# The feed-forward down product with weights standing and tokens streaming, and another order of VectorE's norms in the batch loop

## The chip, the cores and the metric

One NeuronCore of a Trainium2 chip runs the whole program. The metric is the device time of one execution in microseconds (us). Three executions of the kernel before took 1644.08, 1648.54 and 1649.66 us, so the median is 1648.54 us. Matrix products run on TensorE (PE; its weight loads are PEld), elementwise work on VectorE (DVE), ScalarE (ACT) and GpSimd (POOL).

## The reference, cut to what matters

The model has two layers over 32 sequences (B) of 164 tokens (T: 36 image patches and 128 text tokens), width D = 192. A sequence is held as two half tiles of 82 tokens (HT).

```python
h = concatenate([patchify(x) @ W + b + pos_embed, txt])        # (32, 164, 192)
h = h + attn0(layernorm(h))       # 6 heads of 32, with an anchor term
h = h + ffn0(layernorm(h))        # gelu(xn @ in_weight + bias) @ out_weight, hidden 768
h = h + attn1(layernorm(h))       # 12 heads of 16, causal
h = h + moe(layernorm(h))         # top 2 of 8 experts, capacity slots
```

The change sits in `ffn0`: the product of the 768 hidden values of each token with `out_weight` (768 x 192), in float32.

## The kernel before, in words

The program has two parts. In the first, a **batch loop** runs over the 32 sequences as a software pipeline: body i works on sequence i for the first attention, on i - 1 for the feed-forward, on i - 2 and i - 3 for the second attention, and on i + 1 for the next first norm and its q, k and v. Bodies 4 to 29 are one hardware loop, the others are written out; `runs(i, lag)` (line 80) says which parts a body has. Then a second part routes the tokens, moves them to expert slots and runs the experts; the change doesn't touch it, except that SyncE loads the first expert's weights after the last `ffn` rows are added (line 629).

Each engine has its own program, in the order in which body's lines stand (TensorE from line 772, VectorE from 1141, ScalarE from 1305, GpSimd from 661), and meets the others only at semaphores. Nothing plans this order: it is written by hand, and a waiting instruction holds up all that is queued behind it on its engine. Products land in eight PSUM banks; the list `USES` (line 71) gives, in TensorE's order, each product's name, its lag and its bank. `free(name)` (line 775) makes TensorE wait until the bank's product before this one has been copied out (semaphore `taken`), and `need` and `have` (lines 356, 360) wait for `full` and `taken`. So `probs1T_0` in bank 3 waits for `v1` of the body before to be taken, and `probs1T_1` in bank 4 for `x3T`.

The lines that matter around the change, in the order of one body:

- **TensorE:** `proj1` (883), the late scores `scores1_late(0)` (818, 822), `weigh0` (856), then **`ffn`** (961 to 968): for each of the two half tiles, 6 products with the hidden values as the stationary operand (128 x 82) and `out_weight` (192 columns) streaming, summed in bank 6. Then `proj0` (883), which needs VectorE's copy of `att0`; the turn `x4T` (721), `scores1_late(1)`, q0, v0, v1 and k0 (729 to 748), the turn `x3T` (721), `logits` (1010), which needs bank 6 back from ScalarE's copy of q0; in the next body `scores0(0)` (794), `probs1(0)` and `probs1(1)` (844), q1 and k1 (729, 736), `probs1(2)` and `(3)` (844), `scores0(1)` (794), `probs1(4)` and `(5)` (844).
- **ScalarE:** the gelus (1334), `exps1(1)` (1301: six exponentials, each released by a maximum of VectorE's `top1(1)`), the copy of `x4T` (1275), `exps1(2)` (1301), the copies of q0 (1345) and v0.
- **VectorE:** `norm_apply(3)` (1055), `top1(1)` (1083), the copy of `att0` (1214), `invert1(1)` (1093), `add_rows("ffn")` (1062) with the third norm's `norm_stats` and `norm_var` (1040, 1046, 1049), `add_rows("proj0")` with the second norm's, `top1(2)` (1083), `norm_apply(2)` and `norm_apply(1)` (1055), `take_k0` (1132), the copy of v1 (1240), of x3T (1247), `invert1(2)` (1093), the logits (1256); in the next body `top0(0)` (1070), the copy of `probs1T_1` (1109), `norm_apply(0)` (1055), q1 twice (1166), k1 (1172), the copy of `probs1T_3` (1109), `top0(1)` (1070), that of `probs1T_5`, `invert0(0)` (1088) and `over_sum0(0)` (1098). In these names the norms are counted from 0: norm 1 is the second norm, norm 2 the third.
- **GpSimd:** divides probability rows by their sums (`over_sum`, 652 and 657), and turns a variance into 1/sqrt (`inv_std`, 644), which `norm_apply` waits for. Its order is `over_sum1(2)`, `inv_std(2)`, `inv_std(1)`, `over_sum1(3)`, `over_sum1(4)` and `(5)`, and, in the next body, the addition of the projection's bias to `h` (669) and `over_sum0(1)` and `(3)`.

Of the kernel before, what the change touches and what calls it, by code (L numbers as in the profile page):

```python
# [62 lines left out]
C_RESET = C_REV + E  # L63
C_BASE = C_RESET + 1024
C_HALF = C_BASE + 128
C_ROW = C_HALF + 8
C_ALL = C_ROW + 8


# [7 lines left out]
PLACE = {name: n for n, (name, _, _) in enumerate(USES)}  # L77

# [12 lines left out]
def program(nc, patchesT, txt, tok_w, tok_bias, tok_b, wq, wk, wv, wo, anchor_w, anchors, lam,  # L91
# [8 lines left out]
    def sb(name, shape, dt=F32):  # L100
        return nc.alloc_sbuf_tensor(name, shape, dt)
# [10 lines left out]
    h_by_batch = h[:, :, :].rearrange("p (b t) d -> p b t d", t=2)  # L112
    ident = con[:, C_IDENT:C_IDENT + 128]
    ones = con[:, C_ONES:C_ONES + 128]
    mask_bf = sb("mask_bf", [HT, 4 * HT], BF16)
    ident_bf = sb("ident_bf", [HT, HT], BF16)
    logits = sb("logits", [HT, NT, E])
# [68 lines left out]
    var_eps = [cut(HT, 2) for _ in range(4)]  # L186
    rstd = [cut(HT, 2) for _ in range(4)]
    hid = cut(128, FM, T)
    batch_end = cur[0]

    patches = cut(128, PK, B * NPATCH)
# [379 lines left out]
    with nc.Block() as blk:  # L571
# [131 lines left out]
        def _(pe):  # L703
# [68 lines left out]
            def body(i):  # L772
# [185 lines left out]
                if runs(i, 0):  # L958
                    weigh0()
                if runs(i, 1):  # L960
                    b = free("ffn")
                    have(pe, "hid_a", at)
                    have(pe, "hid_b", at)
                    for t in range(2):
                        for m in range(FM):
                            op = mm(b[0:HT, t * D:(t + 1) * D], hid[:, m, t * HT:(t + 1) * HT],  # L966
                                    ffn_out_s[:, m, :], start=(m == 0), stop=(m == FM - 1))
                    op.then_inc(full["ffn"], 1)
                if runs(i, 0):
                    have(pe, "att0", at)  # L970
                    project("proj0", att0, wo_s)
                if runs(i, 3):
                    wait(pe, x_made[3], at(-2))
                    turn("x4T", x4, free("x4T"))
# [43 lines left out]
        def _(dve):  # L1018
# [122 lines left out]
            def body(i):  # L1141
# [33 lines left out]
                if runs(i, 3):  # L1175
                    take_probs("probs1T_3", p1T_unit(3), probs_bank("probs1T_3"), at)
                if runs(i, 0):
                    top0(1, at)
                if runs(i, 3):
                    take_probs("probs1T_5", p1T_unit(5), probs_bank("probs1T_5"), at)  # L1180
                if runs(i, 0):
                    invert0(0, at)
                    over_sum0(0, at)
                if isinstance(i, int) and i == B:
                    route_end(dve, [bank_of("probs1T_5")], 0, 1, 0, 0)
# [37 lines left out]
                    norm_var(2, stats_made[2], at(0), at(0))  # L1223
                if runs(i, 0):
                    add_rows("proj0", i, at)
                    norm_stats(1, i, stats_made[1])
                    norm_var(1, stats_made[1], at(1), at(1))
                if runs(i, 2):
                    top1(2, at)
                if runs(i, 1):  # L1230
                    norm_apply(2, i - 1, at(0))
                if runs(i, 0):
                    norm_apply(1, i, at(1))
                if runs(i, -1):
                    need(dve, "k0", at)
                    take_k0(bank_of("k0"))
                if runs(i, 2):
                    need(dve, "v1", at)
                    mine = "p (j two d) -> p j two d"
                    V.tensor_tensor(  # L1240
                        v1.rearrange("p t (j two) d -> p (t j) (two d)", two=2).rearrange(
                            "p j (q d) -> p j q d", d=HD1)[:, :, 0:4:3, :],
                        bank_of("v1")[0:HT, 0:2 * D].rearrange(mine, two=2, d=HD1),
                        v_bias_s.rearrange(mine, two=2, d=HD1), ALU.add).then_inc(taken["v1"], 1)
# [23 lines left out]
        @blk.scalar  # L1268
        def _(act):
            A = nc.scalar.activation  # L1270
            act.wait_ge(consts_in, CONSTS)

            def take(name, dst, src, at):
                need(act, name, at)
                A(dst, src, ACT.Copy).then_inc(taken[name], 1)  # L1275

            def first(name, dst, src, scale=1.0):
                act.wait_ge(full[name], 1)
                A(dst, src, ACT.Copy, scale=scale).then_inc(taken[name], 1)

            first("x1T", x1T.rearrange("p c t -> p (c t)"), bank_of("x1T_first")[:, 0:2 * T])
            first("q0", q0.rearrange("p m t -> p (m t)"), bank[0][0:DH, 0:2 * T], scale=HD0 ** -0.5)
            first("v0", v0.rearrange("p t d -> p (t d)"), bank[2][0:HT, 0:2 * D])

            def exps0(t, at):

                for r in range(3):
                    wait(act, nmax0_made[t], at(r + 1, 3))
                    for m in range(2):
                        hd = 3 * m + r  # L1290
                        op = A(p0[:, t, hd, :], bank[r][0:HT, m * T:(m + 1) * T], ACT.Exp,  # L1291
                               bias=nmax0[:, t, hd:hd + 1], accum_out=sum0[:, t, hd:hd + 1])
                    op.then_inc(taken[f"scores0_{t}"], 1)

            def exps1(g, at):
                t, dst, w = (0, p1a, HT) if g == 0 else (1, p1b, T)
                for r in range(3):
                    wait(act, nmax1_made[g], at(r - 5, 3))
                    for n, (m, odd) in enumerate(((0, 0), (0, 1), (1, 0), (1, 1)) if g == 0 else ((g - 1, 0), (g - 1, 1))):
                        hd = 6 * m + 2 * r + odd  # L1300
                        op = A(dst[:, hd, :], bank[r][0:HT, n * w:(n + 1) * w], ACT.Exp,  # L1301
                               bias=nmax1[:, t, hd:hd + 1], accum_out=sum1[:, t, hd:hd + 1])
                    op.then_inc(taken[f"scores1_{g}"], 1)

            def body(i):
                at = counter(act, i, (-5, -4, -3, 1, 2, 3))
                if runs(i, 3):
                    take("probs1T_0", p1T_unit(0), probs_bank("probs1T_0"), at)
                if runs(i, 0):
                    exps0(0, at)  # L1310
                if runs(i, 3):
                    take("probs1T_2", p1T_unit(2), probs_bank("probs1T_2"), at)
                    take("probs1T_4", p1T_unit(4), probs_bank("probs1T_4"), at)
                if runs(i, 0):
                    exps0(1, at)
                if runs(i, 1):
                    take("x2T", x2T.rearrange("p c t -> p (c t)"), bank_of("x2T")[:, 0:2 * T], at)
                if runs(i, -1):
                    take("x1T", x1T.rearrange("p c t -> p (c t)"), bank_of("x1T")[:, 0:2 * T], at)
                if runs(i, 3):  # L1320
                    take("att1", att1, bank_of("att1")[0:DH, 0:2 * T], at)
                if runs(i, 0):
                    take("probs0T_0", p0T_unit(0), p0_bank("probs0T_0"), at)
                    take("probs0T_1", p0T_unit(1), p0_bank("probs0T_1"), at)
                if runs(i, 2):
                    exps1(0, at)
                if isinstance(i, int) and i == 1:
                    act.wait_ge(weights_in, 16 * N_WEIGHTS)
                if runs(i, 1):
                    for half, name in enumerate(("hid_a", "hid_b")):  # L1330
                        need(act, name, at)
                        for j in range(3):
                            m = 3 * half + j
                            op = A(hid[:, m, :], bank_of(name)[:, j * T:(j + 1) * T], ACT.Gelu,  # L1334
                                   bias=ffn_bias_s[:, m:m + 1])
                        op.then_inc(taken[name], 1)
                if runs(i, 2):
                    exps1(1, at)
                if runs(i, 3):
                    take("x4T", x4T.rearrange("p c t -> p (c t)"), bank_of("x4T")[:, 0:2 * T], at)  # L1340
                if runs(i, 2):
                    exps1(2, at)
                if runs(i, -1):
                    need(act, "q0", at)
                    A(q0.rearrange("p m t -> p (m t)"), bank_of("q0")[0:DH, 0:2 * T], ACT.Copy,
                      scale=HD0 ** -0.5).then_inc(taken["q0"], 1)
                    take("v0", v0.rearrange("p t d -> p (t d)"), bank_of("v0")[0:HT, 0:2 * D], at)
                if isinstance(i, int) and i == B - 1:
                    route_exps(act, 0, 1, 0)

            batch_loop(act, body)


# [290 lines left out]
def constants():  # L1644
# [13 lines left out]
    c[:, C_BASE:C_BASE + 128] = np.repeat(np.arange(G) * GROUP_SLOTS, TOPK * GT)  # L1658
    c[:, C_HALF:C_HALF + 8] = -0.5
    c[:, C_ROW:C_ROW + GT] = (GT * (G - 1) + np.arange(GT))[None, :] * HT + p[:, None]  # L1660
    return c


# [62 lines left out]
```

## Time and profile before

| | us |
|---|---|
| median of three executions | 1648.54 |
| the profiled execution | 1645.41 |
| its span, first to last instruction | 1643.6 |
| busy: TensorE, its weight loads | 1547.8, 1351.9 |
| busy: VectorE, ScalarE, GpSimd | 868.6, 870.9, 775.3 |

The profile is one execution. A busy share is an average over a batch loop of some 1,000 us and an expert part of some 550 us that have different limits, so it is read by stretches. A line of the timeline merges instructions of one line that follow each other on an engine: start, length of the whole, engine, line, operation, shapes, count, and in brackets the engine's idle time before it with what ended it. A float32 product is recorded as two matmul instructions, a transpose as one.

### The profile page before, as it was taken

The numbers are of one execution on the slowest core, as the hardware profiler recorded it, in microseconds if no ns is written. First come the engines' busy times: TensorE is split into PE (matmuls) and PEld (weight loads), VectorE is DVE, ScalarE is ACT, GpSimd is POOL, SyncE is SP. The second block draws the span as 40 slices with busy tenths as digits, with TensorE's granted clock in tenths as the row PEclk, the third lists the DMA queues.
The fourth block names the chain that finished last, engine by engine and source line by source line (L and its number), as shares of the span: only waits on it lengthen the run. The fifth ranks groups of instructions, "written<-read, shape, count | busy, mean of one in ns | idle before, by whom it ended". The sixth has DMA issues, their size and how long they took to land. (4 is left out here: it accounts for less than half of the span.)

```text
span 1643.6 us, 39931 instructions
## 1 busy us (share of the span) xinstructions
PE 1547.8 (94%) x14640; PEld 1351.9 (82%) x14640; DVE 868.6 (53%) x2546; ACT 870.9 (53%) x3307; POOL 775.3 (47%) x692
## 2 busy tenths in 40 slices
PE   7799999999999999999999997779788999999996
PEld 6678888888888888888888886668778999999996
DVE  2377787777777777777777867543120212210101
ACT  1367677677677677677676773412222232233332
POOL 0134434444343433434444442505676877876456
PEclk9689999999999999999999997769898999999998
DMA  9995000000000000000000000264232333333322
GB/s 254 174 206 173 1 0 0 0 0 0 0 0 0 0 0 0 0 0 0 0 0 0 0 2 1 56 183 129 66 72 69 94 73 79 88 78 82 88 49 42
DMA packets 102296, 84.67 MB, mean 52 GB/s; under 512 B 33775, under 2 KB 96197, under 8 KB 102244
## 3 DMA queue, kind: packets, MB, share of 16 engines
q1 hardware_dynamic: 62668, 58.34, 14.5%
q0 software_dynamic: 33024, 16.67, 5.5%
q10 hardware_dynamic: 6552, 8.95, 1.7%
q8 instruction: 34, 0.56, 0.1%
q14 instruction: 18, 0.15, 0.0%
HBM read 39.92 MB, written 42.95 MB: 50 GB/s over the span
## 5 line engine op out<-in xcount | busy, mean ns | idle before, releaser
L1301 ACT ACTIVATE arena<-bank,arena 82x82 f32<-82x82 f32 (+1 forms) x768 | 263.7, 359 | 117.2 <-DVE arena L1083 117.2
L657 POOL TENSOR_TENSOR arena<-arena 82x492 f32<-82x492 f32 x180 | 178.4, 1004 | 241.2 <-DVE arena L1093 241.2
L1509 PE MATMUL bank<-arena 128*104 128x192 f32 x1536 | 265.2, 330 | 0.0
L1509 PEld LDWEIGHTS bank<-arena 128*104 128x104 f32 x1536 | 245.4, 170 | 15.8 <-issue 15.8
L1275 ACT ACTIVATE arena<-bank 82x492 f32<-82x492 f32 (+1 forms) x318 | 151.0, 525 | 178.3 <-PE bank L844 107.2
L1489 PE MATMUL bank<-arena 128*128 128x208 f32 (+1 forms) x1536 | 235.7, 354 | 0.0
L1489 PEld LDWEIGHTS bank<-arena 128*128 128x128 f32 (+1 forms) x1536 | 204.0, 193 | 17.0 <-issue 16.6
L644 POOL TENSOR_TENSOR arena<-arena,con 82x2 f32<-82x2 f32 x128 | 89.1, 696 | 258.2 <-DVE arena L1049 258.2
L544 POOL DMA_INDIRECT slots_in<-arena,to_slot_g x128 | 181.0, 1414 | 50.9 <-issue 49.9
L1426 POOL DMA_INDIRECT arena<-slots_out,from_slot_g x112 | 164.5, 1469 | 40.7 <-issue 37.9
L1553 DVE SCALAR_TENSOR_TENSOR arena<-arena,h 82x192 f32<-82x192 f32 x56 | 19.8, 412 | 281.0 <-DMA arena<-slots_out,from_slot_g 281.0
L652 POOL TENSOR_TENSOR arena<-arena 82x492 f32<-82x492 f32 x64 | 92.6, 1463 | 155.7 <-DVE arena L1088 155.7
L1590 ACT ACTIVATE arena<-bank 128x416 f32<-128x416 f32 (+1 forms) x256 | 89.5, 437 | 130.3 <-PE bank L1489 130.3
L1301 ACT ACTIVATION_READ_ACCUMULATOR arena<-bank,arena 82x1 f32 x768 | 155.6, 203 | 0.0
L729 PE MATMUL bank<-arena 128*96 128x164 f32 (+1 forms) x896 | 154.7, 314 | 0.0
L1291 ACT ACTIVATE arena<-bank,arena 82x164 f32<-82x164 f32 x384 | 144.7, 392 | 8.3 <-DVE arena L1070 8.3
L1083 DVE TENSOR_REDUCE arena<-bank 82x2 f32<-82x328 f32 (+1 forms) x288 | 125.0, 487 | 44.4 <-PE bank L809 41.2
L966 PE MATMUL bank<-arena 128*82 128x192 f32 x768 | 132.7, 330 | 3.3 <-ACT arena L1334 3.0
L729 PEld LDWEIGHTS bank<-arena 128*96 128x96 f32 (+1 forms) x896 | 131.7, 182 | 1.1 <-issue 0.5
L966 PEld LDWEIGHTS bank<-arena 128*82 128x82 f32 x768 | 115.2, 153 | 20.4 <-issue 9.2
L1608 ACT ACTIVATE arena<-bank 104x384 f32<-104x384 f32 x56 | 27.4, 490 | 171.7 <-PE bank L1509 171.7
L844 PE MATMUL bank<-con,arena 82*82 82x82 f32 x1152 | 106.9, 244 | 7.5 <-DVE arena L1109 7.2
(127 smaller groups left out, 2574.0 us busy)
## 6 DMA issues: line engine op xcount, KB each, us to landing
slots_in<-arena SPq DMA_DIRECT2D x1, 10088.0 KB, 65.7
arena<-slots_in SPq DMA_DIRECT2D x64, 157.6 KB
slots_out<-arena SPq DMA_DIRECT2D x1, 9984.0 KB, 92.1
slots_out<-arena ACTq DMA_DIRECT2D x56, 156.0 KB
arena<-in_wi SPq DMA_DIRECT2D x16, 384.0 KB, 5.9
arena<-in_wo_moe SPq DMA_DIRECT2D x8, 576.0 KB, 8.0
out<-arena SPq DMA_DIRECT2D x14, 240.0 KB
arena<-in_patchesT SPq DMA_DIRECT2D x2, 1296.0 KB, 11.2
```

The costliest lines, as they stand in the source:

```text
L544: nc.gpsimd.indirect_dma_start(out=slots_in, out_offset=bass.IndirectOffsetOnAxis(ap=to_slot_g[:, n:n + 1], axis=0), in_=xg[:, n % GT, :], ...
L657: op = P.tensor_tensor(rows, rows, inv, ALU.mult)
L729: mm(b[0:wide, m * T:(m + 1) * T], w[:, 1 - half, col + m * wide:col + (m + 1) * wide], xT[:, 1 - half, :], start=(m == 0), stop=False)
L844: op = tr(b[0:HT, j * HT:(j + 1) * HT], src, ident[0:HT, 0:HT])
L966: op = mm(b[0:HT, t * D:(t + 1) * D], hid[:, m, t * HT:(t + 1) * HT], ffn_out_s[:, m, :], start=(m == 0), stop=(m == FM - 1))
L1083: V.tensor_reduce(o, s, AX.X, ALU.max, negate=True).then_inc(nmax1_made[g], 1)
L1275: A(dst, src, ACT.Copy).then_inc(taken[name], 1)
L1291: op = A(p0[:, t, hd, :], bank[r][0:HT, m * T:(m + 1) * T], ACT.Exp, bias=nmax0[:, t, hd:hd + 1], accum_out=sum0[:, t, hd:hd + 1])
L1301: op = A(dst[:, hd, :], bank[r][0:HT, n * w:(n + 1) * w], ACT.Exp, bias=nmax1[:, t, hd:hd + 1], accum_out=sum1[:, t, hd:hd + 1])
L1426: P.indirect_dma_start(out=yg[:, n, :], out_offset=None, in_=slots_out, in_offset=bass.IndirectOffsetOnAxis(ap=from_slot_g[:, n:n + 1], ax ...
L1489: return mm(hid_banks[b][:, k * SLOTS:(k + 1) * SLOTS], wi_s[e][rows, c, m * 128:(m + 1) * 128], xinT[e % 2][rows, c, :], start=start, sto ...
L1509: op = mm(y_banks[e % 2][0:CT, t * D:(t + 1) * D], hidT[e % 2][:, m, t * CT:(t + 1) * CT], wo_moe_s[e][:, m, :], start=(m == 0), stop=(m = ...
```

## The change

- TensorE: the down product is turned. `ffnT` (bank 6) sums six products with `out_weight`'s first 128 columns as the stationary operand (128 x 128) and all 164 tokens of the hidden values streaming. The last 64 columns are done in three pairs of products with a stationary operand of 128 x 64 each, one in the array's columns 0 to 63 (hidden blocks 0 to 2), one in 64 to 127 (blocks 3 to 5), which leaves two part sums on different partitions. ScalarE copies both to `ffT`, after `exps1(1)`. After `proj0`, TensorE turns the 128 columns back (a transpose of 128 x 82 for each half tile) and multiplies the part sums with a constant `stacked` (two 64 x 64 identities, one on the other), which turns and adds them, into `ffn`, now in bank 4. VectorE's `add_rows("ffn")` is as before.
- VectorE: `invert0(0)` goes ahead of `top0(1)`. The second norm's statistics and variance go behind `top1(2)` and `norm_apply(2)`, and `norm_apply(1)` behind `take_k0`.
- The constants grow by 64 columns; GpSimd's and SyncE's programs stay as they are.

```diff
+C_STACK = C_HALF + 8
...
-        + [("scores1_1", 2, 0), ("att0", 0, 5), ("ffn", 1, 6), ("proj0", 0, 7), ("x4T", 3, 5)]
+        + [("scores1_1", 2, 0), ("att0", 0, 5), ("ffnT", 1, 6), ("proj0", 0, 7), ("ffn", 1, 4), ("x4T", 3, 5)]
...
+    stacked = con[:, C_STACK:C_STACK + 64]
...
+    ffT = cut(128, 2 * T)
...
                 if runs(i, 1):
-                    b = free("ffn")
+                    b = free("ffnT")
                     have(pe, "hid_a", at)
-                    have(pe, "hid_b", at)
-                    for t in range(2):
-                        for m in range(FM):
-                            op = mm(b[0:HT, t * D:(t + 1) * D], hid[:, m, t * HT:(t + 1) * HT],
-                                    ffn_out_s[:, m, :], start=(m == 0), stop=(m == FM - 1))
-                    op.then_inc(full["ffn"], 1)
+                    for m in range(FM):
+                        if m == 3:
+                            have(pe, "hid_b", at)
+                        mm(b[:, 0:T], ffn_out_s[:, m, 0:128], hid[:, m, :], start=(m == 0), stop=False)
+                    for m in range(3):
+                        for half in range(2):
+                            op = mm(b[64 * half:64 * half + 64, T:2 * T], ffn_out_s[:, m + 3 * half, 128:D],
+                                    hid[:, m + 3 * half, :], start=False, stop=(m == 2))
+                    op.then_inc(full["ffnT"], 1)
                 if runs(i, 0):
                     have(pe, "att0", at)
                     project("proj0", att0, wo_s)
+                if runs(i, 1):
+                    have(pe, "ffnT", at)
+                    b = free("ffn")
+                    for t in range(2):
+                        tr(b[0:HT, t * D:t * D + 128], ffT[:, t * HT:(t + 1) * HT], ident)
+                        op = mm(b[0:HT, t * D + 128:(t + 1) * D], ffT[:, T + t * HT:T + (t + 1) * HT], stacked,
+                                start=True, stop=True)
+                    op.then_inc(full["ffn"], 1)
...
                 if runs(i, 0):
+                    invert0(0, at)
                     top0(1, at)
                 if runs(i, 3):
                     take_probs("probs1T_5", p1T_unit(5), probs_bank("probs1T_5"), at)
                 if runs(i, 0):
-                    invert0(0, at)
                     over_sum0(0, at)
...
                 if runs(i, 0):
                     add_rows("proj0", i, at)
-                    norm_stats(1, i, stats_made[1])
-                    norm_var(1, stats_made[1], at(1), at(1))
                 if runs(i, 2):
                     top1(2, at)
                 if runs(i, 1):
                     norm_apply(2, i - 1, at(0))
                 if runs(i, 0):
-                    norm_apply(1, i, at(1))
+                    norm_stats(1, i, stats_made[1])
+                    norm_var(1, stats_made[1], at(1), at(1))
                 if runs(i, -1):
                     need(dve, "k0", at)
                     take_k0(bank_of("k0"))
+                if runs(i, 0):
+                    norm_apply(1, i, at(1))
...
                 if runs(i, 2):
                     exps1(1, at)
+                if runs(i, 1):
+                    take("ffnT", ffT, bank_of("ffnT")[:, 0:2 * T], at)
                 if runs(i, 3):
                     take("x4T", x4T.rearrange("p c t -> p (c t)"), bank_of("x4T")[:, 0:2 * T], at)
...
+    c[p, C_STACK + p % 64] = 1.0
```

## Rows read from the trace of the kernel before

**Rows 1.** Busy time in stretches; columns: stretch, length, engines' busy (instructions), clock, DMA.

```profile
200.00:900.00 700.00, 696.62 (x8037) 592.21 (x8036) 531.86 (x1520) 512.00 (x2099) 285.38 (x300) 1.00 0.00 0
...
402.00:432.38 30.38, 30.23 (x351) 25.69 (x350) 23.11 (x66) 22.22 (x91) 12.41 (x13) 1.00 0.00 0
```

**Rows 2.** Timeline of TensorE over one body, from the second projection on.

```profile
402.93 1.87 PE L729 MATMUL bank<-arena 128*128 128x164 f32 x12
404.74 1.11 PE L736 MATMUL bank<-arena 64*128 64x164 f32 x12
405.77 1.53 PE L883 MATMUL bank<-arena 96*82 96x192 f32 x8
...
409.62 4.10 PE L966 MATMUL bank<-arena 128*82 128x192 f32 x24
413.56 1.47 PE L883 MATMUL bank<-arena 96*82 96x192 f32 x8
414.86 0.45 PE L721 MATMUL bank<-con,arena 82*128 82x82 f32 x4
...
420.76 0.72 PE L1010 MATMUL bank<-arena 128*82 128x8 f32 x8
422.17 1.05 PE L844 MATMUL bank<-con,arena 82*82 82x82 f32 x12
423.06 1.29 PE L729 MATMUL bank<-arena 128*96 128x164 f32 x8
...
426.72 1.09 PE L844 MATMUL bank<-con,arena 82*82 82x82 f32 x12
```

**Rows 3.** Timeline of ScalarE: the end of two groups of exponentials, and a copy.

```profile
413.44 0.21 ACT L1301 ACTIVATION_READ_ACCUMULATOR arena<-bank,arena 82x1 f32 x1
...
420.08 0.21 ACT L1301 ACTIVATION_READ_ACCUMULATOR arena<-bank,arena 82x1 f32 x1
420.17 0.44 ACT L1345 ACTIVATE arena<-bank 96x328 f32<-96x328 f32 x1
```

**Rows 4.** Timeline of VectorE over the same body.

```profile
411.98 0.48 DVE L1214 COPY arena<-bank 96x328 f32<-96x328 f32 x1
...
413.88 0.55 DVE L1062 TENSOR_TENSOR h<-bank,h 82x384 f32 x1
...
415.67 0.55 DVE L1062 TENSOR_TENSOR h<-bank,h 82x384 f32 x1
416.32 0.62 DVE L1040 BATCH_NORM_STATS2 arena<-h 82x6 f32 x2
...
417.40 1.30 DVE L1083 TENSOR_REDUCE arena<-bank 82x2 f32<-82x328 f32 x3
418.62 1.60 DVE L1055 TENSOR_SCALAR arena<-h,arena 82x192 f32 x4
420.14 0.48 DVE L1132 TENSOR_TENSOR arena<-bank,arena 96x328 f32<-96x328 f32 x1
420.55 0.54 DVE L1240 TENSOR_TENSOR arena<-bank,arena 82x384 f32<-82x384 f32 x1
421.01 0.48 DVE L1247 COPY arena<-bank 128x328 f32<-128x328 f32 x1
...
422.26 1.31 DVE L1070 TENSOR_REDUCE arena<-bank 82x2 f32<-82x328 f32 x3 [0.45 <-PE bank L794]
...
425.13 1.02 DVE L1166 SCALAR_TENSOR_TENSOR arena<-bank,con,arena 96x328 f32<-96x328 f32 x2 [0.26 <-PE bank L736]
```

**Rows 5.** Durations (minimum/median/maximum, ns) of the norms' application on VectorE, 418.0 to 421.0.

```profile
L1055 DVE TENSOR_SCALAR arena<-h,arena x4: 365/366/729, 418.6 to 419.9; 82x192 f32 x4
```

**Rows 6.** Timeline of GpSimd over the same body.

```profile
417.56 0.69 POOL L644 TENSOR_TENSOR arena<-arena,con 82x2 f32<-82x2 f32 x1 [1.09 <-DVE arena L1049]
418.23 1.01 POOL L657 TENSOR_TENSOR arena<-arena 82x492 f32<-82x492 f32 x1
421.67 1.97 POOL L657 TENSOR_TENSOR arena<-arena 82x492 f32<-82x492 f32 x2 [2.44 <-DVE arena L1093]
423.60 0.86 POOL L669 TENSOR_TENSOR h<-h,arena 82x384 f32 x1
```

More of the change, by code:

```diff
@@ L65 @@
 C_HALF = C_BASE + 128
-C_ROW = C_HALF + 8
+C_STACK = C_HALF + 8
+C_ROW = C_STACK + 64
 C_ALL = C_ROW + 8
```

## The prediction

> **What bounds the kernel now.** First the table of stretches. Between 200 and 900 us TensorE is busy for 696.62 of 700 us at the full clock, and one body takes 30.38 us, of which TensorE works 30.23 and VectorE 23.11 [rows 1]. So it looks as if whatever TensorE saves per body is won. But TensorE's share tells only that it seldom waits; whether it can run ahead depends on how much later than needed the other engines are not. So I read, second, one body on each engine [rows 2, 3, 4, 6], and looked for idle time in brackets. VectorE has none from 413.88, where it adds the `ffn` rows, to 422.26, where it idles 0.45 us before `top0(0)`; then again 0.26 us before 425.13 [rows 4]. So in these 11 us VectorE has 0.71 us to spare, and most of the change acts there. Who waits for it: `probs1(0)` of the next body needs v1 taken, and v1's copy ends at 421.09 [rows 4] where `probs1(0)` starts at 422.17 [rows 2]: about 1 us to spare.
>
> Third, the norms' application. Four instructions, minimum 365 ns and median 366, but one took 729 [rows 5]. It is the first of the group at 418.62, and GpSimd's division ran from 418.23 to 419.24 [rows 4, 6]: the application finished 0.11 us after GpSimd did. VectorE's instruction was held until GpSimd's was over.
>
> **TensorE's terms.** Removed: 24 matmul instructions, from 409.62 to `proj0` at 413.56, 3.94 us [rows 2]. Added, first, 12 instructions with 128x128 weights and 164 columns: the same form took 402.93 to 404.74, 1.81 us [rows 2]. Second, three pairs on half the array's columns. The nearest rows are six products on half the array's rows, 64*128, that overlap in pairs: 404.74 to 405.77, 1.03 us [rows 2]. I take 1.03; without overlap it would be the 1.81 of the full form, and I see nothing by which it could be under 1.03. Third, the way back: two transposes of 128 columns and two products of 64. A transpose of 82 columns comes every 0.074 us (12 from 422.17 to 423.06), so 128 columns 0.11; instructions of 8 columns take 0.72 us for 8, of which the last one's way out is some 0.2, so 0.07 each, which I take for 64 columns too [rows 2]. 2 x 0.11 + 4 x 0.07 = 0.50 us; at most double. Sum: 1.81 + 1.03 + 0.50 = 3.34 against 3.94, 0.60 us saved per body, if nobody waits.
>
> An instruction of 192 columns takes 3.94 / 24 = 0.164 us, one of 164 columns so 0.140; 12 are 1.68, and 0.13 of the 1.81 passes as the array goes over to the form with half the rows. The Trainium skill, "TensorEngine Tiling (Array Packing)", Key Properties, says that a change of tiling mode drains the engine; the turned product adds a mode, 128x64, to the stream, and with free changes the saving would be near 0.9 instead of 0.60.
>
> **The way of the `ffn` rows.** ScalarE's last read of `exps1(1)` starts at 413.44; its next instruction can start 0.09 later, as from 420.08 to 420.17 [rows 3]. So the copy of `ffnT` starts at 413.53, although TensorE has it ready near 412.6 (409.62 + 1.81 + 1.03, and a block's last result is out some 0.16 after the next block's start, as 409.62 + 4.10 against 413.56 [rows 2]). It takes 0.44, as the copy of q0 [rows 3]: 413.97. TensorE starts 0.15 us after a copy it waits for (420.17 + 0.44 to 420.76, [rows 2, 3]): 414.12. Meanwhile it does `proj0`, from about 412.55 (att0 is copied at 412.46, [rows 4]) to 413.85, so it stands 0.27. The way back ends at 414.62, its result is out 0.16 later, a wait ends some 0.1 after that, and VectorE adds the `ffn` rows at **414.9 instead of 413.88** [rows 4]: 1.0 us late, bounds 0.7 and 1.5. Queued behind that addition are all of VectorE's later steps.
>
> **VectorE's order.** From `ffn` to `proj0` 1.79 us, then 0.65 to the next [rows 4]: `top1(2)` at 417.35, where it was 417.40. So far the two parts cancel: the statistics moved behind it gave back 1.08 us (416.32 to 417.40). `norm_apply(2)` at 418.57 needs 0.58 for two, since GpSimd is idle (the four before took 1.52 to the next start, less the 0.36 of the hold, 0.29 each); statistics 1.08; `take_k0` at 420.23. Its maxima set, ScalarE takes q0, and TensorE's `logits` starts 0.1 earlier than before.
>
> Now GpSimd. `inv_std(1)` can start only after the moved variance, at 420.4 where it was 417.56, and `over_sum1(3)` is queued behind it. It starts 0.66 us after `inv_std` does (417.56 to 418.23, [rows 6]): at 421.06. `norm_apply(1)` waits for the same `inv_std`, which ends 0.69 after its start, so VectorE can't start before 421.1. GpSimd is first, every time, by some 0.05 us, and by the 729 ns row the application is held until 422.07. Before, VectorE was at its maxima when GpSimd started, and lost only half of that. Then the second application, and v1 at **422.40 instead of 420.55**: 1.0 from `ffn`, and the rest from standing before `norm_apply(1)`; `take_k0` hides only its own 0.41. If it weren't held: 421.7.
>
> **What is late next.** v1 is copied at 422.40 + 0.54, and TensorE starts 0.15 after that: `probs1(0)` at 423.09 instead of 422.17, **0.9 us late**. x3T, 0.46 behind v1, is ready for `probs1(1)`. q1 follows at 423.97 instead of 423.06, and q1's copy on VectorE at 426.0 instead of 425.13 [rows 2, 4]; from there VectorE goes as before, 0.9 later, to the copy of `probs1T_3`, which `probs1(5)`, the second half of the group of 426.72 [rows 2], waits for, itself 0.9 later by TensorE's order. All after it goes with TensorE as before, up to `proj1`, the `att1` side and the next `ffnT`, since nothing between has room to catch up. The reciprocal moved ahead of `top0(1)` delays ScalarE's second exponentials by its 0.2 us and starts GpSimd's `over_sum0(1)` about a microsecond earlier; both are inside the room that the 0.9 gives, so nothing. So one body takes 0.9 us more: 31.3.
>
> The chain runs whole from bodies 2 to 3 up to 30 to 31: 29 times 0.9 = 26 us. The ends are waits in line without cover; the last `ffn` rows come 1 us later, and with them SyncE's load of the first expert: 1 to 2 us. The 32 KB of further constants are nothing beside the first loads, and the expert part is unchanged. On the profiled execution: 1645.41 + 28 = **1673**. That execution is 3.1 us under the median of the three shown; I leave the 3 us within the range. A change of 0.3% (5 us) is about what a measurement of this kernel can tell from none.
>
> **The rivals.**
>
> *Faster: TensorE stays the bound.* If VectorE's delay were absorbed, 32 x 0.60 = 19 us come off: 1626. For it: 30.23 of 30.38 busy. Against: it needs the `ffn` rows by about 414.3, before ScalarE has even copied them, and `norm_apply(1)` unhindered. Chance 0.12.
>
> *No difference.* A detour of 0.7 instead of 1.0 and no hold leave VectorE 0.7 + 0.4 late against its 0.71 of room, and the earlier q0 gives back 0.1: within 5 us, say 1648. 0.08.
>
> *Slightly slower: only the hold misses.* If VectorE takes its port first at `norm_apply(1)`, v1 is 1.15 late instead of 1.85, TensorE 0.2, and `probs1(5)` 0.25: 29 x 0.25 = 7, so 1653. It decides on the 0.05 us between two starts. 0.10.
>
> *The forecast*, 1658 to 1680: 0.50.
>
> *Much slower: a second hold, or halves that don't overlap.* GpSimd's `over_sum1(4)` and `(5)` now start at 423.5, and the bias addition follows 1.93 later (421.67 to 423.60, [rows 6]), at 425.45; VectorE's `norm_apply(0)` comes at 425.4. If GpSimd's addition goes first, VectorE is held to 426.3: 0.6 more per body, 29 x 1.5 + 1.5 = 45, so 1690. Or the halves run one by one: the block ends 0.8 later, of which `proj0`'s 0.27 of standing hides a part; 0.5 more per body, 1687. Together 0.20. For the first of these, the Trainium skill, "SBUF — State Buffer", Who interferes with whom, says that VectorE and GpSimd hold their shared pair of ports exclusively for a whole instruction and that the first to issue gets it; by that, VectorE at 425.4 would stand in line ahead of the addition, and the second hold would not happen. The 729 ns row agrees with the first half; no row here shows two waiting at once.
>
> *That the change doesn't do what it says* is excluded by the diff: the product is the same sum, and every new wait is in it.
>
> **The numbers.** Slower 0.50 + 0.20 + 0.10 = 0.80, same 0.08, faster 0.12. The range leaves out the faster case and no difference (0.20) and reaches to both slower rivals: 1650 to 1692.
>
> **What would show it.** Right: a body of about 31.3 us; `ffnT` in 2.84 us; TensorE idle some 1.7 us per body, at the way back for ScalarE's copy (0.3) and at `probs1(0)` for VectorE's v1 (about 1); the `ffn` rows added about 5.3 us after the block starts, where it was 4.26; one application per body near 1 us long with GpSimd's division beside it; the `logits` 0.1 early. Wrong: a body under 30.4 us; `norm_apply(1)` at 365 ns twice (the hold misses); pairs at 0.14 us per instruction instead of 0.07; or VectorE with idle time left between the `ffn` rows and `top0(0)`.

## The result and the profile after

The changed kernel takes 1685.34 us (median of 4 executions, 1681.44 to 1688.69) against 1646.31 us for the kernel before (4 executions): a ratio of 1.0235, 95% interval 1.021 to 1.026. The profiled execution took 1684.79 us, 39.4 more than the 1645.41 of before. The forecast was 1673, with a range of 1650 to 1692.

The table of stretches of the changed kernel answers to [rows 1]; its columns are the same. Two bodies of the loop, each from the start of one down product to the start of the next, and the same 700 us:

```profile
391.13:423.66 32.53, 31.35 (x359) 26.03 (x356) 23.61 (x66) 22.60 (x93) 12.03 (x14) 0.95 0.00 0
423.66:455.06 31.40, 30.01 (x359) 24.86 (x356) 23.52 (x66) 22.71 (x93) 12.02 (x14) 1.00 0.00 0
200.00:900.00 700.00, 670.75 (x7823) 556.55 (x7818) 518.19 (x1453) 499.78 (x2027) 265.21 (x287) 0.98 0.00 0
```

There are two kinds of body. The common one takes 31.40 us where it was 30.38. Eight of the 26 bodies in the steady loop (the bodies 4 to 29) take 32.5 to 32.6, and in them the granted clock isn't 1.00. TensorE's timeline in a common body, against [rows 2]:

```profile
423.66 1.95 PE L969 MATMUL bank<-arena 128*128 128x164 f32 x12
425.54 1.06 PE L972 MATMUL bank<-arena 128*64 128x164 f32 x12
426.64 1.53 PE L886 MATMUL bank<-arena 96*82 96x192 f32 x8
428.15 0.31 PE L982 MATMUL bank<-con,arena 128*82 128x128 f32 x1
428.29 0.29 PE L983 MATMUL bank<-con,arena 128*82 128x64 f32 x2
...
428.66 0.46 PE L724 MATMUL bank<-con,arena 82*128 82x82 f32 x4
...
434.78 0.72 PE L1024 MATMUL bank<-arena 128*82 128x8 f32 x8 [0.35 <-ACT arena L1362]
435.50 0.80 PE L797 MATMUL bank<-arena 32*82 32x164 f32 x12
437.04 1.05 PE L847 MATMUL bank<-con,arena 82*82 82x82 f32 x12 [0.74 <-DVE arena L1255]
437.92 1.29 PE L732 MATMUL bank<-arena 128*96 128x164 f32 x8
439.14 0.80 PE L739 MATMUL bank<-arena 64*96 64x164 f32 x8
...
442.46 0.62 PE L847 MATMUL bank<-con,arena 82*82 82x82 f32 x6 [0.26 <-DVE arena L1123]
```

The turned product is short: from 423.66 to `proj0` at 426.64, 2.98 us instead of 3.94. The way back starts 4.49 us after the block and takes 0.51. Then TensorE waits 0.35 us at `logits` for q0, 0.74 at `probs1(0)` for v1 and 0.26 before `probs1(5)` for the copy of `probs1T_3`. The numbers in brackets count only from the recorded end of the instruction before; from start to start the last of these waits costs 0.42 us (442.46 - 441.58 = 0.88, where half a group that doesn't wait takes 0.46, from 442.46 to 442.92). `probs1(0)` starts 13.38 us after the block; in [rows 2] it is 422.17 - 409.62 = 12.55. VectorE in the same body, against [rows 4]:

```profile
428.98 0.55 DVE L1076 TENSOR_TENSOR h<-bank,h 82x384 f32 x1 [1.00 <-PE bank L983]
...
430.76 0.55 DVE L1076 TENSOR_TENSOR h<-bank,h 82x384 f32 x1
431.41 1.31 DVE L1097 TENSOR_REDUCE arena<-bank 82x2 f32<-82x328 f32 x3
432.63 0.66 DVE L1069 TENSOR_SCALAR arena<-h,arena 82x192 f32 x2
...
434.28 0.49 DVE L1146 TENSOR_TENSOR arena<-bank,arena 96x328 f32<-96x328 f32 x1
435.17 1.34 DVE L1069 TENSOR_SCALAR arena<-h,arena 82x192 f32 x2 [0.41 <-POOL arena L647]
436.44 0.54 DVE L1255 TENSOR_TENSOR arena<-bank,arena 82x384 f32<-82x384 f32 x1
...
439.26 1.24 DVE L1069 TENSOR_SCALAR arena<-h,arena 82x192 f32 x2
440.41 1.01 DVE L1180 SCALAR_TENSOR_TENSOR arena<-bank,con,arena 96x328 f32<-96x328 f32 x2
```

The `ffn` rows are added 5.32 us after the block starts (4.26 before), after VectorE has idled 1.00. The next thing to see is the difference between three equal pairs of applications (L1069): 0.66 us at 432.63, 1.34 at 435.17, 1.24 at 439.26. GpSimd's timeline, against [rows 6], tells why, with the durations of the one instruction at 435.17 (minimum/median/maximum, ns) behind it:

```profile
434.44 0.69 POOL L647 TENSOR_TENSOR arena<-arena,con 82x2 f32<-82x2 f32 x1 [2.87 <-DVE arena L1063]
435.11 1.01 POOL L660 TENSOR_TENSOR arena<-arena 82x492 f32<-82x492 f32 x1
437.57 1.97 POOL L660 TENSOR_TENSOR arena<-arena 82x492 f32<-82x492 f32 x2 [1.45 <-DVE arena L1107]
439.50 0.88 POOL L672 TENSOR_TENSOR h<-h,arena 82x384 f32 x1
```

```profile
L1069 DVE TENSOR_SCALAR arena<-h,arena x1: 1056/1056/1056, 435.2 to 435.2; 82x192 f32 x1
```

The division starts at 435.11, the application that the same `inv_std(1)` released at 435.17, and it ends 0.11 us after the division: 1056 ns for work of 370. At 439.26 it is the second application of the pair that is held: the bias addition of 439.50 slipped in between the two.

Last, the slower kind of body. In the body of 391.13, q1's group took 2.06 us, against 1.29 in the timeline above:

```profile
404.52 1.05 PE L847 MATMUL bank<-con,arena 82*82 82x82 f32 x12 [0.78 <-DVE arena L1255]
405.41 2.06 PE L732 MATMUL bank<-arena 128*96 128x164 f32 x8
407.40 1.41 PE L739 MATMUL bank<-arena 64*96 64x164 f32 x8
```

The same instructions took longer there. The table of stretches, from the group of `probs1(0)` and `probs1(1)` on, shows the clock:

```profile
404.52:405.41 0.89, 0.89 (x13) 0.89 (x13) 0.89 (x5) 0.23 (x1) 0.36 (x1) 1.00 0.00 0
405.41:408.74 3.33, 3.33 (x19) 2.54 (x16) 2.56 (x6) 2.61 (x13) 2.44 (x3) 0.55 0.00 0
408.74:409.92 1.18, 1.18 (x15) 1.07 (x13) 1.06 (x3) 0.32 (x1) 0.00 (x0) 0.81 0.00 0
409.92:412.00 2.08, 2.08 (x32) 1.86 (x32) 2.08 (x6) 0.95 (x3) 0.96 (x1) 1.00 0.00 0
```

So part of this body ran at the lower of TensorE's two levels, 1.2 GHz (a granted clock of 0.5). It fell 0.89 us after the wait of 0.78 at `probs1(0)` had ended, which itself came after one at `logits`. In the kernel before the granted clock is 1.00 over these 700 us [rows 1].

**Where the 39.4 us are.** From the first down product to the last it is 950.3 us before (76.98 to 1027.25) and 990.2 after (77.55 to 1067.80). The 26 bodies of the steady loop give 36.1 of the 40: 26 x 1.02 = 26.5, and eight at the lower clock for some 1.2 each, 9.5. The bodies at both ends give some 4, and what follows the loop takes back 0.6.

### The profile page after: what moved, and what is told of

It reads as the page before. It is cut to its first block and busy times, and to the rows that moved or that the text cites. A ratio compares the mean times of both kernels' runs of the same rounds, so it can differ in the third digit from the quotient of the medians.

```text
span 1682.9 us, 40384 instructions
## 1 busy us (share of the span) xinstructions
PE 1554.5 (92%) x14832; PEld 1339.2 (80%) x14832; DVE 881.3 (52%) x2546; ACT 884.8 (53%) x3339; POOL 762.9 (45%) x692
## 5 line engine op out<-in xcount | busy, mean ns | idle before, releaser
L660 POOL TENSOR_TENSOR arena<-arena 82x492 f32<-82x492 f32 x180 | 178.5, 1004 | 211.6 <-DVE arena L1107 211.6
L1290 ACT ACTIVATE arena<-bank 82x492 f32<-82x492 f32 (+3 forms) x350 | 164.8, 517 | 201.4 <-PE bank L847 147.7
L732 PE MATMUL bank<-arena 128*96 128x164 f32 (+1 forms) x896 | 164.9, 329 | 1.6 <-DVE h L1076 1.0
L655 POOL TENSOR_TENSOR arena<-arena 82x492 f32<-82x492 f32 x64 | 79.7, 1245 | 158.1 <-DVE arena L1102 158.1
L847 PE MATMUL bank<-con,arena 82*82 82x82 f32 x1152 | 111.9, 247 | 36.1 <-DVE arena L1255 25.1
L732 PEld LDWEIGHTS bank<-arena 128*96 128x96 f32 (+1 forms) x896 | 140.1, 191 | 3.2 <-DVE h L1076 1.3
L1069 DVE TENSOR_SCALAR arena<-h,arena 82x192 f32 (+1 forms) x256 | 121.3, 514 | 40.2 <-POOL arena L647 40.2
L847 PEld LDWEIGHTS bank<-con,arena 82*82 82x82 f32 x1152 | 89.7, 125 | 63.3 <-DVE arena L1255 33.4
```

The costliest lines, as they stand in the source:

```text
L660: op = P.tensor_tensor(rows, rows, inv, ALU.mult)
L732: mm(b[0:wide, m * T:(m + 1) * T], w[:, 1 - half, col + m * wide:col + (m + 1) * wide], xT[:, 1 - half, :], start=(m == 0), stop=False)
L847: op = tr(b[0:HT, j * HT:(j + 1) * HT], src, ident[0:HT, 0:HT])
L1069: op = V.tensor_scalar(XN[n][:, t, :], tile1(b, t).rearrange("p a d -> p (a d)"), mv[n][:, t, 0:1], rstd[n][:, t:t + 1], ALU.subtract, ALU ...
```

## The experiments

In what follows a body's length is the distance between the starts of two down products in the steady loop. Ratios are to the kernel before on the same chip.

**1. The turned product alone.** VectorE's order is put back:

```diff
                     add_rows("proj0", i, at)
+                    norm_stats(1, i, stats_made[1])
+                    norm_var(1, stats_made[1], at(1), at(1))
                 if runs(i, 2):
                     top1(2, at)
                 if runs(i, 1):
                     norm_apply(2, i - 1, at(0))
-                if runs(i, 0):
-                    norm_stats(1, i, stats_made[1])
-                    norm_var(1, stats_made[1], at(1), at(1))
...
```

> The turned down product alone, with VectorE's order as in the kernel before. Theory A (the way of the ffn rows over ScalarE is late and carries through VectorE's queue): the ffn rows are added 5.3 us after the block starts where it was 4.26, top1(2) comes 1.05 later than before, and with it the copy of q0, so TensorE's logits (L1024) waits some 1.3 us for ScalarE; v1 and x3T are 1.05 late as well but TensorE too. A body of 31.4 us at the full clock, 29 to 30 bodies: 30 us slower, and up to 12 more if the granted clock drops to 0.5 again after the longer wait: 1676 to 1690, ratio 1.018 to 1.027. Rival B (the turned product saves 0.6 us of TensorE per body and VectorE's new order alone costs the time): a body of 29.8, ratio 0.99. Rival C (only the sum of both is late): a body of 30.4 to 30.8, ratio 1.00 to 1.01.

Measured: ratio 1.0301 (1.0288 to 1.0315), more than the whole change and a little outside the range that I gave. The common body is 31.38, as theory A had it. The stretches of two bodies:

```profile
390.15:421.53 31.38, 29.97 (x358) 24.88 (x355) 23.10 (x66) 22.60 (x93) 12.42 (x14) 1.00 0.00 0
421.53:454.54 33.01, 31.60 (x358) 26.16 (x355) 23.10 (x66) 22.60 (x93) 12.41 (x14) 0.95 0.00 0
```

Ten of the 26 steady bodies are of the slow kind, and one costs 1.6 instead of 1.2. TensorE's waits are elsewhere, in its timeline of the body from 421.53:

```profile
432.67 0.50 PE L724 MATMUL bank<-con,arena 82*128 82x82 f32 x4 [0.81 <-DVE arena L1069]
433.74 0.72 PE L1024 MATMUL bank<-arena 128*82 128x8 f32 x8 [0.56 <-ACT arena L1361]
```

Now the turn of x3 waits 0.81 us for `norm_apply(2)`, then `logits` for q0. So the late `ffn` rows cost 1.0 us per body by themselves, and the new order on VectorE moves the waits past `logits` without making them shorter. Rival B falls.

**2. The order alone**, in the kernel before: the mirror of the edit above, with `invert0(0)` ahead of `top0(1)`.

> VectorE's new order alone, with the old down product. Theory A: top1(2) comes 1.08 us earlier, the wait at logits goes (0.26), but norm_apply(1) is held about 0.85 us by GpSimd's division that starts just ahead of it, and v1 comes about 0.7 later than before, still about in time for probs1(0); the second hold, at norm_apply(0) by the bias addition, makes q1's copy 0.1 to 0.4 late. A body of 30.1 to 30.6, ratio 0.992 to 1.006. Rival B (the order alone costs the time): a body of 31.2 or more, ratio 1.015 to 1.025.

Measured: 1.0026 (1.0011 to 1.0041), a body of 30.47, the clock at 1.00. The wait at `logits` is gone (it starts 10.83 us after the block, 11.14 before). What comes in its place is 0.20 at `probs1(0)` and this, in TensorE's timeline:

```profile
397.91 0.62 PE L844 MATMUL bank<-con,arena 82*82 82x82 f32 x6 [0.26 <-DVE arena L1109]
```

About 0.3 is won at `logits` and 0.15 at `probs0`, and 0.2 and 0.4 are lost at `probs1(0)` and `probs1(5)`. So the turned product alone costs 1.0 us per body, the order alone 0.1 and both together 1.0: rivals B and C of the first run are out.

**3. The changed kernel without the hold at `norm_apply(1)`.** On GpSimd:

```diff
                     over_sum1(2, at)
+                    over_sum1(3, at)
                 if runs(i, 1):
                     inv_std(2, at(0))
                 if runs(i, 0):
                     inv_std(1, at(1))
                 if runs(i, 2) and not (isinstance(i, int) and i >= B):
-                    over_sum1(3, at)
                     over_sum1(4, at)
```

> The changed kernel with GpSimd's over_sum1(3) moved ahead of inv_std(2) and inv_std(1), so that no division follows inv_std(1). Theory A (VectorE's application of the second norm is held by that division): the application that took 1056 ns takes 370, v1 is copied 0.8 us earlier, the wait at probs1(0) falls from 0.74 to under 0.3 us, a body is 30.7 to 30.8 at the full clock, and fewer stretches have the clock at 0.5: 1650 to 1662, ratio 1.003 to 1.011. Rival B (the 1056 ns are only recorded time, and the wait for inv_std(1) itself or the ffn rows set the body): a body of 31.2 or more, ratio 1.018 or more.

Measured: 1.0068 (1.0055 to 1.0082), a body of 30.73, no body at the lower clock. VectorE's timeline, the pair that took 1.34 us:

```profile
454.93 0.67 DVE L1069 TENSOR_SCALAR arena<-h,arena 82x192 f32 x2 [0.41 <-POOL arena L647]
455.52 0.55 DVE L1255 TENSOR_TENSOR arena<-bank,arena 82x384 f32<-82x384 f32 x1
```

The wait for `inv_std(1)` is the same 0.41; the hold is gone, and with it 0.67 us per body and all the slow bodies: 28 of the 39 us, by one line moved on an engine that is busy 45% of the span.

**4. The same move in the kernel before.**

> The kernel before with the same move of over_sum1(3). The hold of 0.36 us goes, VectorE's v1 and x3T come 0.36 earlier, but TensorE doesn't wait for them: by theory A no change of the body (30.38), ratio 0.998 to 1.002. If a hold costs wherever it stands (rival), 0.3 us per body: ratio 0.994.

Measured: 1.0062 (1.0049 to 1.0075), a body of 30.56. I expected no change and it got slower. VectorE's durations of the step that adds epsilon to the variance (L1049, two numbers per partition) say why:

```profile
L1049 DVE TENSOR_SCALAR arena<-arena x92: 164/166/411, 201.4 to 898.0; 82x2 f32<-82x2 f32 x92
```

The moved division runs while VectorE does the third norm's variance, and this instruction of 165 ns then takes up to 411. In the timeline of one body it took 0.40 us and put everything behind it 0.18 later, `top1(2)`, q0 and `logits` included; the body is longer by just that 0.18. So up to `logits` VectorE's chain bounded the kernel before already: what it loses ahead of `top1(2)` the body loses whole. My 0.71 us of room begins only behind that. The hold of 0.36 at `norm_apply(2)` did go, and as expected nothing was won by it. The trace explains the body, but only half of the ratio: 26 x 0.18 is 4.7 us, and 0.62% of this kernel is 10. The profiled execution, at 1644.87 us, is no longer than that of the kernel before, and what adds the rest to the others isn't shown.

**5. The lower clock.** The changed kernel with two products ahead of `probs1(0)`, into a bank whose contents nobody reads; the output stays the same:

```diff
+                if runs(i, 3) and runs(i, 0):
+                    for _ in range(2):
+                        mm(bank[7][:, 0:T], ident, con[:, 0:T], start=True, stop=True)
                 if runs(i, 3):
                     probs1(0)
```

> The changed kernel with two products more per body (identity by constants, 128 x 164, into bank 7, whose contents nobody reads), ahead of probs1(0), where TensorE waits 0.74 us for v1: 0.55 us of work that fits in the wait. The output is unchanged. Theory D (the bodies of 32.6 us are those in which the granted clock fell to 0.5 after TensorE had waited, and they are a cost of the change of their own): TensorE waits less, the clock stays at 1.00 from 200 to 900 us, all bodies take 31.4, and the kernel is 8 to 12 us faster than the changed one: ratio to before 1.015 to 1.020. Rival E (the clock falls for a reason other than TensorE's waiting, or 0.55 us are too little): as the changed kernel or slower, ratio 1.023 to 1.035.

Measured: 1.0196 (1.0178 to 1.0214). The stretch, to be held against the third line of the first fence:

```profile
200.00:900.00 700.00, 684.80 (x7982) 566.86 (x7985) 523.68 (x1472) 503.60 (x2047) 267.65 (x290) 1.00 0.00 0
```

All 26 steady bodies take 31.40 and none is slow. `probs1(0)` still starts 13.38 us after the block, and the other engines' work is unchanged, so the slow bodies are a cost of TensorE's waiting, apart from the wait itself. By the ratios, 1.0235 less 1.0196, they are 6 us of the change's 39; by the two profiled spans, 1682.9 less 1673.9, they are 9.

**6. Both holds away.** The bias addition is moved a body ahead, and the division between the two `inv_std`:

```diff
-                if runs(i, 3):
-                    wait(pool, x_made[2], at(-2))
-                    hb = tile2(i - 3)
-                    P.tensor_tensor(hb, hb, proj_bias_s, ALU.add).then_inc(proj_bias_added, 1)
...
                     over_sum1(2, at)
+                if runs(i, 2):
+                    wait(pool, x_made[2], at(-1))
+                    hb = tile2(i - 2)
+                    P.tensor_tensor(hb, hb, proj_bias_s, ALU.add).then_inc(proj_bias_added, 1)
                 if runs(i, 1):
                     inv_std(2, at(0))
+                if runs(i, 2) and not (isinstance(i, int) and i >= B):
+                    over_sum1(3, at)
                 if runs(i, 0):
                     inv_std(1, at(1))
```

> The changed kernel with both of GpSimd's holds taken away: the bias addition moved one body ahead, behind over_sum1(2), and over_sum1(3) between inv_std(2) and inv_std(1), when VectorE reads PSUM for top1(2). Theory A: norm_apply(1) is not held, norm_apply(0) only 0.3 us by over_sum1(5), q1's copy comes as soon as TensorE has q1; a body of 30.2 to 30.4, ratio 0.994 to 1.001, where over_sum1(3) alone gave 30.73. Rival (the second hold costs nothing since q1 isn't ready): 30.7, ratio 1.006.

Measured: 1.0067 (1.0051 to 1.0084). The common body is 30.31, so the second hold costs 0.4 us, as expected. But six steady bodies take 31.94 at the lower clock, and the time is that of experiment 3, whose bodies are longer and all alike. The forecast of the ratio missed for that.

**7. VectorE's order with GpSimd's, without the turned product.**

> The kernel before with VectorE's new order and GpSimd's of pool_best, without the turned product. Theory A: only TensorE bounds it; its wait of 0.26 to 0.3 us at logits goes, none comes: a body of 30.05 to 30.15, ratio 0.991 to 0.995. Rival: a wait remains at probs1(0) or probs1(5) as with the order alone (30.47), ratio 1.000 to 1.004.

Measured: 0.9918 (0.9899 to 0.9938), a body of 29.87, the clock at 1.00. The body is 0.2 better than expected, and 0.14 of it is seen: `over_sum0(1)`, which `invert0(0)` now releases before `top0(1)`, no longer makes TensorE wait, and the group of twelve transposes of `probs0` takes 0.98 us instead of 1.12 to the next group.

**8. All of it.** The changed kernel with GpSimd's order of 6, and:

```diff
-... ("ffnT", 1, 6), ("proj0", 0, 7), ("ffn", 1, 4), ("x4T", 3, 5)]
+... ("ffnT", 1, 6), ("x4T", 3, 5), ("ffn", 1, 4), ("proj0", 0, 7)]
...
                     V.tensor_copy(att0, bank_of("att0")[0:DH, 0:2 * T]).then_inc(taken["att0"], 1)
+                if runs(i, 1):
+                    take_probs("ffnT", ffT, bank_of("ffnT")[:, 0:2 * T], at)
...
-                if runs(i, 1):
-                    take("ffnT", ffT, bank_of("ffnT")[:, 0:2 * T], at)
```

with the three steps on TensorE (the turn of x4T, the way back, `proj0`) in that order.

> The version that the theory points to: the changed kernel with GpSimd's order of pool_best, VectorE instead of ScalarE copying ffnT (right behind att0, where VectorE idled 1.2 us), and TensorE doing the turn of x4T in the copy's shadow, then the way back, then proj0. The ffn rows are then added 4.4 us after the block starts (5.3 in the changed kernel, 4.26 before), and the 0.6 us that the turned product saves and the 0.26 at logits are both won, less some 0.3 us at the way back: a body of 29.7 to 29.9, ratio 0.979 to 0.987. Rival (the turned product can't gain, since its way back costs the chain what it saves): 30.1 or more, ratio 0.992 or more.

Measured: 0.9879 (0.9862 to 0.9897), a median of 1624.59 us, the fastest version, though just outside the range of ratios that I gave. Its timeline on TensorE and on VectorE:

```profile
400.48 1.95 PE L970 MATMUL bank<-arena 128*128 128x164 f32 x12
402.36 1.06 PE L973 MATMUL bank<-arena 128*64 128x164 f32 x12
403.55 0.47 PE L725 MATMUL bank<-con,arena 82*128 82x82 f32 x4
404.02 0.31 PE L983 MATMUL bank<-con,arena 128*82 128x128 f32 x1
...
404.53 1.48 PE L887 MATMUL bank<-arena 96*82 96x192 f32 x8
```

```profile
403.46 0.50 DVE L1124 COPY arena<-bank 128x328 f32<-128x328 f32 x1
404.61 0.19 DVE L1108 RECIPROCAL arena<-arena 82x6 f32<-82x6 f32 x1 [0.65 <-ACT arena L1319]
404.85 0.55 DVE L1077 TENSOR_TENSOR h<-bank,h 82x384 f32 x1
```

The copy runs where VectorE had idled, and the `ffn` rows are added 4.37 us after the block starts, almost as before the change. A body is 29.63, all at the full clock. Against experiment 7 the turned product is now worth 0.24 us per body, not 0.60: the block and the way back take 3.07 + 0.51 = 3.58 us where the block took 3.94, the turn and `proj0` around them take 0.2 more than before, and the group ahead of the block (`weigh0`) gives way 0.07 earlier.

**9 and 10. Two of the parts left out.** First, GpSimd's order left as in the changed kernel:

> all_best with GpSimd's order left as it is in the changed kernel. Theory A: the ffn rows are early, but the division starts just ahead of norm_apply(1) again and holds it about 0.9 us; v1 comes some 0.3 us after probs1(0) could start, and the bias addition holds norm_apply(0) so that q1's copy is 0.4 late or more; a body of 30.2 to 30.5 against 29.63, ratio 0.995 to 1.005 against 0.988. Rival (with the ffn rows early VectorE has room for the holds): 29.7, ratio 0.988 to 0.990.

Measured: 1.0006 (0.9993 to 1.0019), a body of 30.53. The two holds cost 0.9 us per body, 1.3% of the kernel, also where the `ffn` rows are in time. Second, VectorE's copy and GpSimd's order, with `proj0` still ahead of the way back:

> pool_best with VectorE instead of ScalarE copying ffnT, and TensorE's order as in the changed kernel (proj0, then the way back). Theory A: the way back starts when proj0 ends, 0.2 us earlier than in pool_best; the ffn rows, top1(2) and the wait at logits come 0.2 us earlier, a body of 30.1 at the full clock against 30.31; whether the clock falls in every fourth body as there I can't say: ratio 0.991 to 1.002. Rival (the order of proj0 and the way back is what all_best won by nothing): 29.65, ratio 0.988.

Measured: 1.0055 (1.0037 to 1.0073), with common bodies of 30.21 and seven steady ones at the lower clock (31.83), which I had left open. The ratio is above the range that I gave. VectorE's copy alone gives 0.1 us (30.31 less 30.21), where I had said 0.2, and TensorE's order the other 0.6: the way back no longer stands behind the 1.3 us of `proj0`.

## Why the prediction was right, and where it wasn't

- **What bounds, and the chain.** The mechanism up to `probs1(0)` was right: the chain over ScalarE's copy and VectorE, not TensorE, sets the time. It said the `ffn` rows 5.3 us after the block starts (5.32 measured), `probs1(0)` 0.9 late (0.83) and the way back 0.50 us (0.51). Experiment 1 shows what the late rows cost in the old order of VectorE (1.0 us per body), experiment 3 what the hold costs in the new one (0.67). With the new order and without holds the late rows still cost 0.4 (experiment 6 against 7, 30.31 against 29.87).
- **That the body came so near is in part luck.** Said were 31.3 us, measured 31.40, but the 1.02 us more than before aren't the 0.9 of the prediction's sum. They are 0.83 at `probs1(0)` and 0.42 at `probs1(5)`, a wait that the sum didn't have, less 0.15 at `probs0`, which comes from the moved reciprocal that the prediction put at nothing, and less 0.07 ahead of the block.
- **The hold at `norm_apply(1)`** came as read from the one row of 729 ns [rows 5]: 1056 ns, with GpSimd 0.06 us ahead. Experiment 3 shows it to be real time.
- **TensorE's saving was mis-sized**: 0.45 us for the block instead of 0.60. The full form took 1.88, not 1.81, and the pairs 1.10, not 1.03. What makes these 0.14 us the runs don't tell apart.
- **The second hold was put as all or nothing.** I weighed whether VectorE or GpSimd would be first, for a pair of instructions as if it were one. VectorE's first application was ahead of the bias addition and the second behind it, and that one was held, 920 ns. It brings q1's copy 16.75 us after the block, between the 16.4 and 17.0 of the two cases, and experiments 3 and 6 put the price of that hold at 0.4 us per body (30.73 less 30.31). The Trainium skill, "SBUF — State Buffer", Who interferes with whom, gives the pair of ports to the instruction that issues first and for its whole length: the trace agrees, instruction by instruction (0.39 us for the first, 0.92 for the second, 0.88 for the addition between them). My conclusion from it, that the second hold would not happen, was wrong.
- **What was missing is the clock.** No term stood for it. Eight steady bodies at the lower level for part of their length cost 9.5 us, most of the 11 between 28 and 39; experiment 5 takes them away. With it the profiled 1684.79 us lies above the 1658 to 1680 that the forecast's own case had. It is inside the range because that reached to the two slower rivals at 1687 and 1690, and neither of them is what happened: the halves do overlap, and the second hold came for one instruction of the two.
- **The other signs.** TensorE was idle 1.39 us per body (31.40 less 30.01) and not 1.7. At the way back none is recorded where 0.3 was said (`proj0` to the next group takes 1.51 us instead of 1.30, so 0.2 at most); at `probs1(0)` it is 0.74 instead of about 1; and the waits at `logits` (0.35) and before `probs1(5)` (0.26) were not named. `logits` starts 11.12 us after the block, 0.02 earlier than before instead of 0.1.
- **The room.** "0.71 us to spare" was right from `top0(0)` on. Ahead of `top1(2)` there is none (experiment 4); I saw the wait at `logits` but didn't say that it made VectorE's chain the bound already before the change.

What stays open is why the clock fell in experiment 6 and not in 3, where TensorE is busy for less of the time. The same stretch in both, 6 first:

```profile
200.00:900.00 700.00, 688.84 (x8127) 574.54 (x8125) 512.40 (x1511) 514.67 (x2102) 274.86 (x298) 0.99 0.00 0
200.00:900.00 700.00, 682.75 (x8096) 566.35 (x8094) 521.50 (x1507) 516.18 (x2099) 273.89 (x296) 1.00 0.00 0
```

So the sum of TensorE's waits doesn't decide it. That several waits in one place do is no answer either as it stands: in both, TensorE waits 0.36 us at `logits` and starts `probs1(0)` some 0.15 late, and experiment 3, which kept the full clock, has 0.26 before `probs1(5)` in addition.

## What to carry to other kernels

A share of 99% on one engine doesn't say that its time is what a change should save: look, for each wait still there, how far behind the others are, and what a detour of a result (here a copy on a third engine behind six exponentials) puts in front of a queue. When two engines are released by the same event, and one of them goes on with a long SBUF operation, look at which starts first; a single instruction of twice its usual length in the trace of before is the sign. And a wait on TensorE can cost more than its length: where the granted clock is seen to fall behind one, it is worth filling or removing even if it is short.

## What the runs showed of the hardware

- VectorE's `tensor_scalar` from SBUF to SBUF was held by a GpSimd operation on SBUF until it was over, 1056 and 920 ns instead of 370, and an instruction on two numbers per partition as well, 411 instead of 165. Its maxima over PSUM beside the same divisions were not: `top0(0)` takes 1.31 us for three in [rows 4] with GpSimd busy beside it [rows 6], and `top1(2)` of the changed kernel takes the same 1.31, with GpSimd idle from 431.57 on.
- The hold goes the other way too: in the body shown of the changed kernel GpSimd's `over_sum0` took 1.49 us instead of 1.00 where VectorE's own `over_sum0`, on SBUF as well, had started 0.05 us ahead of it (445.53 against 445.58).
- The granted clock fell to the 1.2 GHz level in the steady loop of the changed kernel in bodies of which TensorE was busy 31.35 of 32.53 us, with no wait over 0.8 us (0.55 granted from 405.41 to 408.74), and two products of 128 x 164, four instructions, put into such a wait kept it at 1.00.
- Six products of 128 x 64 weights overlap in pairs on the halves of the array's columns: 12 instructions in 1.10 us, where 12 of the full form take 1.88.
